# Three-pass graph network: the fourth picked bucket of each unit copied by VectorE in the second pass

**Profile.** The page is one execution under the profiler, slowest core; times in us unless marked ns, Lnnn a source line. Parts: engine busy times, 40 slices in busy tenths (PEclk is TensorE's granted clock), DMA queues, the critical chain, the costliest instruction groups (busy, mean ns, idle before and its releaser), DMA issues.

```text
span 1812.2 us, 42814 instructions
## 1 busy us (share of the span) xinstructions
PE 1626.2 (90%) x15953; PEld 1389.4 (77%) x15953; DVE 1391.5 (77%) x3823; ACT 1002.0 (55%) x1990; POOL 1271.5 (70%) x1310
## 2 busy tenths in 40 slices
PE   0299999999999977999999999869999999999995
PEld 0177777877777765888888788659998999899994
DVE  7898888887888853566677666558788988898985
ACT  3567666766766555878788788632222322232322
POOL 3587777777777657677777777447767777777772
PEclk9899999999999988999999999969999999999997
DMA  4434444443434346455555555545655665566651
GB/s 126 141 100 118 115 111 114 121 113 115 120 108 110 106 137 183 124 129 159 147 131 158 145 156 146 162 153 173 188 175 176 184 194 185 170 186 188 183 176 48
DMA packets 164880, 261.54 MB, mean 144 GB/s; under 512 B 30791, under 2 KB 133401, under 8 KB 164665
## 3 DMA queue, kind: packets, MB, share of 16 engines
q1 hardware_dynamic: 116026, 159.03, 28.3%
q0 software_dynamic: 48640, 99.69, 21.6%
HBM read 235.47 MB, written 23.13 MB: 143 GB/s over the span
## 4 chain that ended last, share of the span: by engine, by line
PE 51%; POOL 28%; issue 11%; DVE 4%; DMA 3%; ACT 2%; DVEq 0%; SPq 0%; POOLq 0%; ACTq 0%
PE banks L1180 51%; POOL rows L857 28%; DMA rows<-table,src_all 1%; DMA src_in<-src_tab 1%; ACT region_a L1143 1%; DVE stats L1499 1%; ACT region_a L933 0%; PE banks L1268 0%; DMA far<-in_etype_cols 0%; DVE x_or_cnt L1797 0%; POOL x_or_cnt L903 0%; DMA table<-htab 0%; DVE stats L1822 0%; DVE region_b L1630 0%; DVE region_a L1530 0%
## 5 line engine op out<-in xcount | busy, mean ns | idle before, releaser
L857 POOL DMA_INDIRECT rows<-table,src_all x1152 | 1201.9, 1043 | 422.7 <-issue 363.1
L1180 PE MATMUL banks<-region_a 128*128 128x256 bf16 (+2 forms) x6324 | 1038.7, 290 | 7.4 <-DVE region_a L1608 6.9
L1143 ACT ACTIVATE region_a<-banks 128x384 bf16<-128x384 f32 x1508 | 694.4, 500 | 273.9 <-PE banks L1180 273.4
L1180 PEld LDWEIGHTS banks<-region_a 128*128 128x128 bf16 (+2 forms) x6324 | 704.4, 117 | 161.7 <-DVE region_a L1608 9.3
L1180 PE MATMUL banks<-htab,src_hot 128*128 128x128 bf16 (+2 forms) x3536 | 646.9, 268 | 47.1 <-DVE src_hot L2150 21.4
L1180 PEld LDWEIGHTS banks<-htab,src_hot 128*128 128x128 bf16 x3536 | 293.4, 99 | 105.8 <-ACT region_a L1143 44.2
L1180 PE MATMUL banks<-hot,rows 128*128 128x128 bf16 (+1 forms) x3040 | 242.2, 236 | 19.1 <-DMA rows<-table,src_all 16.3
L2150 DVE TENSOR_SCALAR src_hot<-src_in,part_no 128x896 bf16<-128x896 bf16 (+1 forms) x336 | 154.6, 461 | 128.7 <-PE banks L1180 106.4
L1180 PEld LDWEIGHTS banks<-hot,rows 128*128 128x128 bf16 (+1 forms) x3040 | 231.1, 124 | 26.0 <-issue 13.1
L2163 DVE TENSOR_SCALAR region_a<-columns,slot_dst 128x256 f32<-128x256 f32 x676 | 211.7, 380 | 0.0
L1150 ACT ACTIVATE region_a<-banks 128x896 f32<-128x896 f32 (+1 forms) x104 | 88.9, 855 | 194.5 <-PE banks L1180 189.4
(11 more groups left out here) (216 smaller groups left out, 1132.0 us busy)
## 6 DMA issues: line engine op xcount, KB each, us to landing
src_in<-src_tab SPq DMA_DIRECT2D x168, 224.0 KB
src_in<-src_tab SPq DMA_DIRECT2D x168, 192.0 KB
region_b<-in_etype SPq DMA_DIRECT2D x52, 512.0 KB, 5.4
rows<-table,src_all POOLq DMA_INDIRECT x1152
region_b<-type_tab SPq DMA_DIRECT2D x52, 224.0 KB
region_b<-type_tab SPq DMA_DIRECT2D x52, 192.0 KB
table<-htab SPq DMA_DIRECT2D x14, 384.0 KB, 2.6
table<-htab SPq DMA_DIRECT2D x14, 288.0 KB, 2.9
```

Of the source, the lines that this page charges most:

```text
L857: nc.gpsimd.indirect_dma_start(out=to[:, c, :], out_offset=None, in_=tab[layer], in_offset=bass.IndirectOffsetOnAxis(ap=cols[:, c:c + 1], ...
L1143: nc.scalar.activation(picked[u % 2][:, j, :], pick_ps[t % 4], ACT.Copy)\
L1180: return nc.tensor.matmul(to, left, right, start=start, stop=stop)
```

**Starting point.**

- time, median of 3 (lowest to highest): 1818.56 us (1814.79 to 1821.21)
- profiled execution: its time, its span: 1813.98 us, 1812.2 us
- busy in the whole span: PE, DVE, ACT, POOL: 90%, 77%, 55%, 70%
- 880 to 920 us, within the second pass: PE, DVE, ACT, POOL busy: 39.81, 26.66, 33.28, 29.42 us of 40
- granted TensorE clock in 880 to 920 us: 1.00

**Computes.**

```python
def _gnn_layer(x, W, b, src, dst):            # used twice, with W1 and W2
    msg = x[src] @ W.T + b
    summed = jax.ops.segment_sum(msg, dst, num_segments=N_NODES)
    cnt = jax.ops.segment_sum(jnp.ones((src.shape[0],), msg.dtype), dst, num_segments=N_NODES)
    return summed / jnp.maximum(cnt, 1.0)[:, None]

h = jnp.maximum(_layernorm(x, axis=-1), 0.0)
x = x + _L0_gnn_ref(h, ...)                   # layer(h, W1), relu, layer(., W2): passes 1 and 2
h = jnp.maximum(_layernorm(x, axis=-1), 0.0)
# pass 3, inside _L1_gnn_ref
m = jax.nn.relu(jnp.concatenate([h[src], edge_emb_W[edge_type]], -1) @ msg_W.T + msg_b)
agg = jax.ops.segment_sum(m, dst, num_segments=N) / deg
h = h + agg @ upd_W.T + upd_b                 # then layer norm with ln_g, ln_b
x = x + h
```

**Change tried.** A new semaphore, `pick_read_dve`, is added. In the second pass ScalarE leaves out the copy of the fourth bucket (index 3) of each unit; VectorE makes it, in its order behind `destination_hot(u)`, and ahead of `last_adds`, the group's add and the early rows. TensorE waits on the semaphore of whichever engine has the bucket. Passes one and three are as they were.

```diff
--- before.py
+++ after.py
@@ -309,6 +309,7 @@
         unit_summed = sem("unit_summed")
         pick_done = sem("pick_done")
         pick_read = sem("pick_read")
+        pick_read_dve = sem("pick_read_dve")
         messages_ready = sem("messages_ready")
         in_tile_ready = sem("in_tile_ready")
         before_done = sem("before_done")
@@ -461,6 +462,26 @@
             t0, n = HALVES[h]
             return bass.ds(i * STEP + t0, n)
 
+        SHARED = 3
+        MINE = BUCKETS - U
+
+        def wait_copied(eng, c, layer, t):
+
+            b = c.K - OFF[layer]
+            if t < 0:
+                t, b = t + BUCKETS, b - 1
+            if layer == 1 and b < 0:
+                layer, b = 0, b + NB[0]
+            if layer == 0:
+                eng.wait_ge(pick_read, BUCKETS * b + t + 1)
+                return
+            u = [t in own for own in UNITS].index(True)
+            j = t - UNITS[u][0]
+            if j == SHARED:
+                eng.wait_ge(pick_read_dve, U * b + u + 1)
+            else:
+                eng.wait_ge(pick_read, BUCKETS * NB[0] + MINE * b + t + 1 - u - (1 if j > SHARED else 0))
+
         part = lambda k: slice(k * F, (k + 1) * F)
         GROUP_HOT = (0, 2, 4, 6)
 
@@ -1139,6 +1160,8 @@
                         if layer < 2:
                             for j, t in enumerate(UNITS[u]):
 
+                                if layer == 1 and j == SHARED:
+                                    continue
                                 act.wait_ge(pick_done, c.bucket(t))
                                 nc.scalar.activation(picked[u % 2][:, j, :], pick_ps[t % 4], ACT.Copy)\
                                     .then_inc(pick_read, 1)
@@ -1333,11 +1356,11 @@
 
                             t = UNITS[u][j]
                             if t >= 4 or not c.none:
-                                pe.wait_ge(pick_read, c.bucket(t - 4))
+                                wait_copied(pe, c, layer, t - 4)
                             pick(layer, c, u, j).then_inc(pick_done, 1)
                         if u > 0 and j < len(UNITS[u - 1]):
                             t = UNITS[u - 1][j]
-                            pe.wait_ge(pick_read, c.bucket(t))
+                            wait_copied(pe, c, layer, t)
                             sums_free(c, u, j)
                             last = slot_sum(layer, u - 1, j)
                     if u > 0:
@@ -2196,6 +2219,10 @@
                         if hot_next is not None and (layer == 2 or u > 0):
                             group_hot(hot_next)
                         destination_hot(u)
+                        if layer == 1:
+                            t = UNITS[u][SHARED]
+                            dve.wait_ge(pick_done, c.bucket(t))
+                            V.tensor_copy(picked[u % 2][:, SHARED, :], pick_ps[t % 4]).then_inc(pick_read_dve, 1)
                         if u == 0 and not first:
                             last_adds(b - 1)
                         if hot_next is not None and u == 0 and layer < 2:
```

**Forecast.** TensorE was taken to bound the second pass. 6 us of recovered waits less 2 us of late VectorE work gave 4 us: 1818.6 - 4 = 1814.5 us, range 1806 to 1823.

**Outcome.** Slower: a run takes 0.63% more time than it did.

With the change the kernel takes 1827.34 us (median of 13 runs, 1823.44 to 1834.59), against 1815.39 us before (13 runs, 1812.82 to 1823.87). The ratio is 1.0063, with a 95% interval from 1.0046 to 1.0079: slower by 0.0063 x 1815.39 = 11.4 us. Of the same kernel before, the three runs that the forecast started from had a median of 1818.56 us. The profiled execution took 1822.47 us, 8.5 us more than the one of before.

A forecast was written before the change was run, and what follows sets the result against it.

The forecast's parts named there:

- 6 us of waits given back: Second pass: TensorE's recoverable waits for copies, about 5.3 us in the 420 us window, 6 us over the whole pass.
- TensorE sets the time of the second pass, so only its waits count: Second pass: TensorE busy 39.81 of 40 us; only its 19.1 us of waits for copies in 420 us can be given back.
- 13.8 of the 19.1 us of waits for copies stay, at the starts of blocks: About 13 block starts, each 1.06 us of picks waiting for the first three copies, which ScalarE keeps.
- The other 5.3 us can be recovered: Waits after ScalarE's work for finished units, and at the eighth pick where no group sum follows: 5.3 us in 420 us.
- VectorE has room for the copies: Second pass: 120 copies of about 0.5 us, 60 us in all, bring VectorE from 26.66 to about 32 of 40 us.
- The bank is free in time: In most units VectorE finishes the fourth pick's copy before TensorE wants the bank, four picks later.
- Late work on VectorE costs 2 us: Where rows of finished units fill VectorE, some copies, hot matrices or adds come late; 2 us taken off the gain.
- The strongest other side: VectorE stands at the copy and the next hot matrices come late, 1825 us: VectorE waits for the fourth pick, delaying next hot matrices 0.1 us in 120 units, net 6 us; slower overall: chance 0.17.

**Why the prediction was wrong.**

The main cause: VectorE, which takes its instructions in order, stood at each copy until TensorE had done the fourth pick of the unit, and what it had to do next came that much later. One measure is used below, from one trace of each kernel: the time from the second to the last of the 15 block adds of the second pass, 13 blocks. The kernel before, with nothing added but that standing, needed 423.0 us for them, against 415.1 us before and 423.8 us with the change: 7.9 of the 8.7 us. An extra VectorE instruction of the copy's length that doesn't stand cost nothing there (415.0 us).

The forecast was a gain of 4 us: 6 us of waits given back, 2 us lost by late work. Measured were a loss of 11.4 us by the ratio (1.0063), and in the 13 blocks nothing given back and 8.7 us lost.

**TensorE sets the time of the second pass, so only its waits count.** Right. It was busy 39.81 of 40 us in places, and the loss appears as waits of TensorE: 25.0 us of weight loads and 7.0 us of matmuls for ScalarE in 680 to 1100 us, against 16.6 and 2.5 us before.

**13.8 of the 19.1 us of waits for copies stay, at the starts of blocks.** Right. In 740 to 1160 us TensorE's weight loads waited 0.48 us 14 times and 0.28 or 0.29 us 26 times before, and 15 and 27 times in the kernel in which VectorE makes about 95 of the 120 fourth copies without loss.

**The other 5.3 us can be recovered.** This step was wrong. With the fourth copy on VectorE in all units but the block starts and the ten with statistics, TensorE's weight loads waited 17.5 us for ScalarE in 740 to 1160 us, exactly as before. The longest such wait before came right after a square root that had stood 2.35 us for its variance:

```profile
1040.92 0.30 ACT L971 ACTIVATE std<-var,eps 128x3 f32<-128x3 f32 x1 [2.35 <-DVE var L1836]
...
1041.65 0.10 PEld L1180 LDWEIGHTS banks<-htab,src_hot 128*128 128x128 bf16 x1 [1.65 <-ACT region_a L1143]
```

In the kernel with most copies on VectorE that wait was still there, 1.72 us at 1039.88 us. So this wait follows from ScalarE standing for VectorE, and not ScalarE short of time for copies. For the smaller ones outside the starts, under 1 us each, the cause wasn't looked at one by one.

**VectorE has room for the copies.** Right. It was busy 326.7 of 420 us (740 to 1160 us) with the change, and 328.5 us with the extra instruction that cost nothing in the pass. The copy was put at 0.5 us and took 0.553 us.

**The bank is free in time.** Right for this place: TensorE waited for a VectorE copy once, 0.3 us. With the copies moved behind the work on finished rows it waited 13.1 us, and the kernel took 1.0115 times as long as before (1.0085 to 1.0144).

**Late work on VectorE costs 2 us.** This is the step that turned the sign: the term measured 8.7 us. It counted the copies' length against VectorE's free time, and not the standing and what comes right behind it. From the first pick of a unit to VectorE's add of a group's sums it took 1.01 us before (median of 38), 2.65 us with the change, and 2.65 us with the standing alone. The copy itself did not delay the typical add: the add starts 0.85 us after the fourth pick ends, with the copy of 0.55 us in between or without it. Two engines were waiting for what came later:

- ScalarE takes the square root of VectorE's variance and has the copies of the next unit behind it. It stood 20.0 us instead of 8.8 us ahead of ten square roots, and 17.3 us with the standing alone. With the fourth copies of the ten units that hold these variances back on ScalarE it stood 9.7 us, the 13 blocks took 416.0 us, and the kernel 1.0027 times before (1.0007 to 1.0047).
- TensorE's first sum of a block waits for the block's add, up to 0.9 us. With the fourth copy of only the first unit of each block back on ScalarE this went, the 13 blocks took 420.0 us, and the kernel 1.0013 times before (0.9993 to 1.0033). This is the smaller part: with the ten units alone put back the wait stayed at 2.1 us in all, and the 13 blocks were only 0.9 us above before.

With both kinds back the 13 blocks took 415.5 us, and the kernel 1.0014 times before (0.9993 to 1.0034), which can't be told from no change. The Trainium skill, "TensorE: Matmul & The Clock Gate", in "Architectural detail: the array is 16× 32×32, not 1× 128×128", calls the queues of ScalarE and VectorE strict FIFO. The traces agree: ScalarE's copies stood behind a square root that waited 1.60 us, and TensorE stopped for 1.45 us.

**The strongest other side: VectorE stands at the copy and the next hot matrices come late, 1825 us.** The standing was right, but the victim was another, so it is by luck that the time came near (1827.34 us). TensorE's waits for the next unit's hot matrices (`src_hot`) in 680 to 1100 us stayed at one each of loads and matmuls, 3.8 and 3.5 us (5.0 and 4.7 us before). The matrices are made a whole unit ahead; the variance and the block's add are not.

Open: by the ratio the kernel is 11.4 us slower, the profiled pair differs by 8.5 us and the 13 blocks by 8.7 us. The rest can't be told from the spread of the executions. In the eight profiled kernels VectorE's first `dst_hot` matrix of the second pass started between 665.6 and 675.4 us, where all of them have done the same work, and from it to the second block add it took 77.8 to 84.3 us, 81.1 us before and 83.3 us with the change. The profiled execution with the extra instruction took 9.3 us more than the one before, although its 13 blocks took as long. How the two costs, at the square roots and at the block's add, overlap is open: put back alone they gave 7.8 and 3.8 us, together 8.3 us.

**What to carry to other kernels.**

Before work with a wait is put into an engine's order, list what comes right behind it there and who waits for that: the price is set by when the wait is released, not only by the length of the work, it is paid where someone waits for what comes behind, and free time of the engine on average says nothing of it. Test it by putting in the wait alone and the work alone; here they cost 7.9 and 0 us of 415.1 us. And before an engine is relieved, check that the waits for it end in its own busy time, and not in its standing for somebody else.

**What the runs showed of the hardware that was not expected.**

- A copy of a 128x384 fp32 bank to bf16 takes 553 ns on VectorE and 492 to 498 ns on ScalarE, so work moved this way grows by a tenth.
- From the fourth pick's end to VectorE's add of a group's sums 0.85 us passed in the typical unit, the same with the copy of 0.55 us in between and with nothing in between (medians of 38 and 37 adds). In one unit shown it was 1.33 us with the copy and 1.06 us without. In the program the load of a register with the add's place stands there too; whether that load takes the time wasn't tested.
- A wait put in for 120 units, with no work, made the kernel slower by 0.51% (0.31 to 0.72), while 66 us of added VectorE work (120 times 0.549 us) in the same places moved it by 0.15% (-0.01 to 0.31).
